# Wide self-attention: the relative-bias table from 64 products over near and far keys, the later-key mask as a row of the table, spread by VectorE and ScalarE

### Which function is being tuned?

```python
def _L0_attn_ref(x, Wq, Wkv, Wout, bout, rel_emb):    # x: (128, 64, 128), 16 heads of 64, one key/value head
    q = (x @ Wq).reshape(B, N, h, dh).transpose(0, 2, 1, 3) * scale
    kv = x @ Wkv
    k, v = (kv[..., :dh], kv[..., dh:])
    sim = jnp.einsum('bhid,bjd->bhij', q, k)
    rel_pos = pos[None, :] - pos[:, None]
    rp_bucket = _relative_position_bucket(rel_pos)    # 32 buckets of the distance back
    bias = rel_emb[rp_bucket]
    sim = sim + bias.transpose(2, 0, 1)[None] * bias_scale
    sim = jnp.where(causal, -jnp.finfo(sim.dtype).max, sim)     # causal: the key lies later than the query
    attn = jax.nn.softmax(sim, axis=-1)
    out = jnp.einsum('bhij,bjd->bhid', attn, v)
    return out.reshape(B, N, h * dh) @ Wout + bout
```

### Which lines change?

The 0/1 table gets a 97th row that is 1 for every later key, and the embedding parts get a 97th row of -1e30, so that the products contain the mask; the causal mask is taken out of the constants. The products change shape: weights of 97x64 write 64 partitions at once (32 for near keys, 32 for far keys), two banks for the two halves of the heads, 64 products in all. Near keys lie on partitions 0 to 31, far keys on 32 to 63, so the spread into a_bias crosses partitions: it is eight instructions on 32 partitions, four on VectorE (the first 32-row group of each sequence, from one bank) and four on ScalarE (the second, from the other bank), in the same step after the tile's own work there. The near copies fill 2 x 8 x 32 key places, the far ones 8 x 32. The first scores wait for all eight. VectorE also writes the row of -1e30 ahead of the products.

```diff
     tok = np.arange(P) % S
     j = np.arange(S)
 
-    put("causal_add", np.where(j[None, 0:32] > (tok % 32)[:, None], np.float32(NEG), np.float32(0)))
-
     n = np.maximum(np.arange(2 * S - 1) - (S - 1), 0)
     nf = np.maximum(n, 1).astype(np.float32)
     large = 16 + (np.log(nf / np.float32(16)) / np.float32(np.log(128 / 16)) * 16).astype(np.int32)
     bucket = np.where(n < 16, n, np.minimum(large, 31))
-    put("toeplitz", np.tile((np.arange(32)[:, None] == bucket[None, :]).astype(np.float32), (3, 1)))
+    later = np.arange(2 * S - 1)[None, :] < S - 1
+    put("toeplitz", np.concatenate([np.tile(np.arange(32)[:, None] == bucket[None, :], (3, 1)), later]).astype(np.float32))
 
     dist = tok[:, None] - j[None, :]
     for name, drop in (("mask_global", dist < 0), ("mask_local", (dist < 0) | (dist >= WINDOW))):
...
     k["a_bias"] = early("a_bias", [P, 2, 4, 96])
     k["a_row"] = early("a_row", [P, D])
 
-    k["toeplitz"] = early("toeplitz", [96, 2 * S - 1], BF16)
-    k["rel_parts"] = early("rel_parts", [96, HEADS], BF16)
+    k["toeplitz"] = early("toeplitz", [97, 2 * S - 1], BF16)
+    k["rel_parts"] = early("rel_parts", [97, HEADS], BF16)
 
 
     temp, _, _ = allocator(nc, first, "prep")
...
             heads = tensor[:, t, :, :, :].rearrange("p e c j -> p (e c) j")
             return heads[:, :, 32:ROW] if kind else heads[:, :, 0:32]
 
+        def bias_places(b, half):
+
+            rows = slice(64 * b + 32 * half, 64 * b + 32 * half + 32)
+            places = k["a_bias"][rows, :, :, :].rearrange("p e c (n j) -> p (e c) n j", j=32)
+            return places[:, :, 0:3:2, :], places[:, :, 1, :]
+
+        def bias_sums(half, far):
+
+            sums = ss[32 * far:32 * far + 32, half, 0:256].rearrange("p (j h) -> p h j", h=8)
+            return sums if far else bcast(sums, 2, 2)
+
         with nc.Block() as block:
             @block.sync
             def _(sp):
...
                     after(pe, kv_done, t)
                     after(pe, biased, t, 1)
                     if t == 0:
-                        pe.wait_ge(bias_ready, 3)
+                        pe.wait_ge(bias_ready, 8)
                     gate(k, pe)
                     for c in range(4):
                         for late in range(2):
...
                 def relative_bias(t, ring):
                     if t == 0:
                         pe.wait_ge(toeplitz_done, 1)
-                        pe.wait_ge(rel_steps, 6)
-                        for jj in range(32):
-                            for far in range(2):
-                                for g in range(4):
-                                    first, at, heads = S - 1 - jj + 32 * far, 256 * far + 8 * jj, 8 * (g % 2)
-                                    last = pe.matmul(ss[g * 32:g * 32 + 32, 0, at:at + 8], k["toeplitz"][:, first:first + 32],
-                                                     k["rel_parts"][:, heads:heads + 8], start=True, stop=True)
+                        pe.wait_ge(rel_steps, 7)
+                        for e in range(2):
+                            for jj in range(32):
+                                last = pe.matmul(ss[0:64, e, 8 * jj:8 * jj + 8], k["toeplitz"][:, S - 1 - jj:S + 63 - jj],
+                                                 k["rel_parts"][:, 8 * e:8 * e + 8], start=True, stop=True)
                         last.then_inc(bias_psum, 1)
 
 
...
                     after(act, o_psum, t)
                     act.activation(oT[:, t % 2, :, :].rearrange("p (h c) (b i) -> p b h c i", h=2, b=2),
                                    oo[:, :, 0:256].rearrange("p (b h) (c i) -> p b h c i", h=2, c=4), ACT.Copy).then_inc(o_done, 1)
+
+
+                def spread_bias(t, ring):
+                    if t == 0:
+                        act.wait_ge(bias_psum, 1)
+                        for b in range(2):
+                            near, far = bias_places(b, 1)
+                            act.activation(near, bias_sums(1, 0), ACT.Copy, scale=float(DH) ** 0.5).then_inc(bias_ready, 1)
+                            act.activation(far, bias_sums(1, 1), ACT.Copy, scale=float(DH) ** 0.5).then_inc(bias_ready, 1)
 
 
                 def weights_parts(t, ring):
...
                 act.preload_act_table_set("exp_and_others")
                 act.wait_ge(constants_loaded, 16)
                 act.activation(toe[:, :], const(k, "toeplitz"), ACT.Copy).then_inc(toeplitz_done, 1)
-                skewed(act, NT, [(1, apply), (1, high_parts), (2, turned), (5, exponent), (3, queries(0)), (2, reorder), (3, key_value), (3, queries(1)), (7, outT),
+                skewed(act, NT, [(1, apply), (1, high_parts), (2, turned), (5, exponent), (3, queries(0)), (2, reorder), (2, spread_bias), (3, key_value), (3, queries(1)), (7, outT),
                                  (0, weights_parts)], 8)
 
             @block.vector
...
                         return
                     dve.wait_ge(rel_loaded, 48)
                     by_parity = rel[:, :].rearrange("p (h c e) -> p h e c", h=2, e=2)
-                    dve.tensor_copy(parts3[0][:, :].rearrange("p (h e c) -> p h e c", h=2, e=2), by_parity).then_inc(rel_steps, 1)
+                    dve.tensor_copy(parts3[0][0:96, :].rearrange("p (h e c) -> p h e c", h=2, e=2), by_parity).then_inc(rel_steps, 1)
                     dve.wait_ge(rel_steps, 1)
                     dve.tensor_tensor(remainder[0][:, :].rearrange("p (h e c) -> p h e c", h=2, e=2), by_parity,
-                                      parts3[0][:, :].rearrange("p (h e c) -> p h e c", h=2, e=2), ALU.subtract).then_inc(rel_steps, 1)
+                                      parts3[0][0:96, :].rearrange("p (h e c) -> p h e c", h=2, e=2), ALU.subtract).then_inc(rel_steps, 1)
                     dve.wait_ge(rel_steps, 2)
                     dve.tensor_copy(parts3[1][:, :], remainder[0][:, :]).then_inc(rel_steps, 1)
                     dve.wait_ge(rel_steps, 3)
...
                     dve.wait_ge(rel_steps, 4)
                     dve.tensor_copy(parts3[0][32:64, :], parts3[1][32:64, :]).then_inc(rel_steps, 1)
                     dve.tensor_copy(parts3[0][64:96, :], remainder[1][64:96, :]).then_inc(rel_steps, 1)
+                    dve.memset(parts3[0][96:97, :], DROPPED).then_inc(rel_steps, 1)
 
 
                 def low_parts(t, ring):
...
                 def spread_bias(t, ring):
                     if t == 0:
                         dve.wait_ge(bias_psum, 1)
-                        dve.wait_ge(constants_loaded, 16)
-                        causal = bcast(const(k, "causal_add"), 1, 8)
-                        near, far = (ss[:, 0, 256 * n:256 * n + 256].rearrange("p (j h) -> p h j", h=8) for n in range(2))
-                        heads = k["a_bias"][:, :, :, :].rearrange("p e c j -> p (e c) j")
-                        for at in (0, S):
-                            dve.scalar_tensor_tensor(out=heads[:, :, at:at + 32], in0=near, scalar=float(DH) ** 0.5, in1=causal,
-                                                     op0=ALU.mult, op1=ALU.add).then_inc(bias_ready, 1)
-                        dve.tensor_scalar(heads[:, :, 32:S], far, float(DH) ** 0.5, None, ALU.mult).then_inc(bias_ready, 1)
+                        for b in range(2):
+                            near, far = bias_places(b, 0)
+                            dve.tensor_scalar(near, bias_sums(0, 0), float(DH) ** 0.5, None, ALU.mult).then_inc(bias_ready, 1)
+                            dve.tensor_scalar(far, bias_sums(0, 1), float(DH) ** 0.5, None, ALU.mult).then_inc(bias_ready, 1)
 
 
                 def ffn_weights(t, ring):
```

### Where does the old version spend its time?

One profiled execution on the slowest core, in us unless ns is written; L12 is line 12 of the kernel. 1 busy time (PEld: TensorE's weight loads), 2 busy tenths in 40 slices (PEclk: granted clock), 3 DMA queues, 4 the chain that ended last, 5 costly groups with the idle time before them and its releaser, 6 DMA issues. The chain is left out here.

```text
span 988.2 us, 45528 instructions; the slowest of 8 cores (980.9 to 988.2 us)
## 1 busy us (share of the span) xinstructions
PE 879.1 (89%) x18241; PEld 695.1 (70%) x18241; DVE 809.9 (82%) x1919; ACT 707.6 (72%) x1700; POOL 679.7 (69%) x1154
## 2 busy tenths in 40 slices
PE   4899999999999999778999999999966665998786
PEld 3788999899889898646666666666642224776774
DVE  2787888888888887469999999999978996786784
ACT  3676777777777775258888888888857783665773
POOL 2777788888888876389999999999957413332332
PEclk9999999999999999959999999999989995998897
DMA  3322000000000000000101111111000000000000
GB/s 102 71 63 58 4 25 4 25 4 24 4 25 4 4 4 4 10 20 24 26 22 24 27 22 24 27 23 23 21 2 1 0 1 1 3 3 2 3 4 23
DMA packets 38837, 18.79 MB, mean 19 GB/s; under 512 B 16291, under 2 KB 37990, under 8 KB 38630
## 3 DMA queue, kind: packets, MB, share of 16 engines
q1 hardware_dynamic: 38196, 15.80, 6.7%
q10 hardware_dynamic: 434, 0.07, 0.0%
HBM read 15.34 MB, written 0.52 MB: 16 GB/s over the span
## 5 line engine op out<-in xcount | busy, mean ns | idle before, releaser
L921 POOL TENSOR_TENSOR sa_sc<-sa_sc,sa_rs 128x256 f32<-128x256 f32 (+1 forms) x128 | 103.5, 829 | 53.7 <-DVE sa_rs L840 53.7
L654 PE MATMUL sa_misc<-w_h,sa_oT 128*128 128x128 f32 x1024 | 129.5, 280 | 0.5 <-DVE w_x L846 0.5
L1268 POOL TENSOR_TENSOR ca_sc<-ca_sc,ca_mx 128x1024 f32<-128x1024 f32 x64 | 121.7, 1902 | 4.0 <-DVE ca_mx L1192 3.9
L654 PEld LDWEIGHTS sa_misc<-w_h,sa_oT 128*128 128x128 f32 x1024 | 119.1, 191 | 1.5 <-issue 1.5
L914 POOL TENSOR_TENSOR sa_sc<-sa_sc,sa_mx 128x256 f32<-128x256 f32 (+1 forms) x128 | 104.7, 838 | 7.5 <-DVE sa_mx L828 7.5
L603 PE MATMUL sa_qq<-sa_xT,w_a_wq 128*128 128x128 f16 x1536 | 108.7, 221 | 1.1 <-ACT sa_qT L714 1.1
L603 PEld LDWEIGHTS sa_qq<-sa_xT,w_a_wq 128*128 128x128 f16 x1536 | 97.1, 101 | 2.4 <-issue 1.4
L714 ACT ACTIVATE sa_qT<-sa_qq 128x512 f32<-128x512 f32 x128 | 76.1, 595 | 22.6 <-PE sa_qq L603 22.6
L1187 DVE TENSOR_TENSOR ca_sc<-ca_ss,ca_mask 128x1024 f32<-128x1024 f32 x64 | 77.7, 1213 | 9.9 <-PE ca_ss L1055 9.9
L1091 PE MATMUL ca_pp<-w_constant,ca_sc 128*128 128x128 f32 x512 | 84.0, 288 | 0.7 <-ACT ca_pt L1150 0.7
L1150 ACT ACTIVATE ca_pt<-ca_pp 128x512 f32<-128x512 f32 x128 | 76.1, 598 | 8.7 <-PE ca_pp L1091 5.7
(11 more groups left out here) (342 smaller groups left out, 2418.9 us busy)
## 6 DMA issues: line engine op xcount, KB each, us to landing
ca_contextT<-in_ctx_dram SPq DMA_DIRECT2D x64, 64.0 KB, 2.6
w_x<-in_x_dram SPq DMA_DIRECT2D x7, 512.0 KB, 4.4
ca_mask<-in_mask_BxSxS_ff_dram SPq DMA_DIRECT2D x64, 32.0 KB, 1.8
w_h<-in_L_attn_Wq_dram SPq DMA_DIRECT2D x1, 512.0 KB, 4.0
w_h<-in_L_attn_Wout_dram SPq DMA_DIRECT2D x1, 512.0 KB
raw_x_wq<-in_L_xattn_Wq_dram SPq DMA_DIRECT2D x1, 512.0 KB
raw_x_wk<-in_L_xattn_Wk_dram SPq DMA_DIRECT2D x1, 512.0 KB
raw_x_wv<-in_L_xattn_Wv_dram SPq DMA_DIRECT2D x1, 512.0 KB
```

What stands on the lines that cost most here:

```text
L654: last = pe.matmul(y_psum_at, oT[:, s, c, :], k["a_wo"][:, c, :], start=c == 0, stop=c == 7)
L921: pool.tensor_tensor(v, v, bcast(rs[:, t % 2, late, :], 2, 32 + 32 * late), ALU.mult).then_inc(prob_done, 1)
L1268: pool.tensor_tensor(sc[:, ring % 4, :, :], sc[:, ring % 4, :, :], bcast(mx[:, s, :], 2, S), ALU.subtract).then_inc(shifted, 1)
```

### How fast was the old version?

| | us |
|---|---|
| median of 3 runs (986.35 to 988.19) | 988.11 |
| the profiled execution: its own time | 990.0 |
| its span on the slowest core, core 7 (all cores: 980.9 to 988.2) | 988.2 |
| TensorE busy on core 7 | 879.1 (89%) |
| VectorE busy | 809.9 (82%) |
| ScalarE busy | 707.6 (72%) |
| GpSimd busy | 679.7 (69%) |

### What was expected?

It took the pipeline's filling, where TensorE seemed to pause for its instructions behind the input loads, as the bound; first keys at 15.7 instead of 17.8 us meant 2.1 us less, carried through to 986.0 us, range 983.5 to 988.5 us.

### Faster or slower?

The kernel needs nearly the same time, 0.32% more.

The kernel with the change takes 991.51 us and the kernel before 988.11 us (medians of 15 runs each); the ratio is 1.0032, 95% interval 1.0021 to 1.0044. It is slower by about 3.2 us. The medians are over all runs; the ratios leave out the runs in which the cores of a die showed a lower clock and took some per cent longer.

What follows compares the result with a forecast made beforehand.

Steps and rivals of the forecast that it cites:

- The pause of 5.36 us in the old products would fall away: Pipeline fill: TensorE's 5.36 us stand after 218 of 256 products falls outside the table or vanishes, with 384 instructions fewer.
- 64 products in about 1 us: Table products at the start: the 64 new products take TensorE about 1 us at the old density or less.
- ScalarE's four copies put 2.0 us onto the chain of the first tiles: After ScalarE's two reorders, to 12.6 us: four spreading copies, 0.60 or 0.38 us each, about 2.0 us, to 14.6.
- First keys at 15.7 us instead of 17.8: Tile 0's first keys' product: starts at 15.7 us instead of 17.8, after about 1.1 us of tile 1 work.
- The lead carries through to the end, since each later step is chained to this one: From the start to the kernel's end: the 2.1 us gained on core 7, the slowest, stays in the total time.
- The strongest case against: First tiles' scores: the pause shifts there, costing 5.4 us, with copies adding 2.0 us; about 990.3 us, slower given 0.10.

### Why was the prediction wrong?

It forecast 986.0 us, 0.2% faster, and the kernel is 0.32% slower, outside the range of 983.5 to 988.5 us.

- **The pause of 5.36 us in the old products would fall away: right.** TensorE had 384 instructions less to read there, and no pause is left before 29 us. With the product count alone changed, tile 0's scaling of scores came at 19.8 us on average over the cores, against 22.7 and 21.5 us in two executions of the old start, so 1.7 to 2.9 us earlier.
- **64 products in about 1 us: wrong, without effect.** They took 3.55 us, from 8.06 to 11.61 us, and VectorE's low part of tile 0 ended at 11.78 us anyway.
- **ScalarE's four copies put 2.0 us onto the chain of the first tiles: right.** They were busy 1.91 us, from 12.35 to 14.34 us; with the count changed and these copies left out, the way from tile 0's low part to the first keys was 1.94 us shorter, and tile 0's scaling 2.2 us earlier, than in the full change.
- **First keys at 15.7 us instead of 17.8: 15.63 us on the slowest core, in part by luck.** That core was the earliest of the eight (15.63 to 17.02 us, mean 16.18), and 17.80 us was a late one before (16.46 to 18.25 us, mean 17.35). So the gain of 2.1 us was 1.2 us on average, and at tile 0's scaling 0.7 us (22.0 against 22.7), less than the 1.2 us by which two executions of the old start differ.
- **The lead carries through to the end, since each later step is chained to this one: this step failed.** The pause was not a matter of the products; it belongs to the end of a block of 256 instructions, of which TensorE's stream has one every 256. Taking 384 away, a block and a half, moved all later ends by half a block against the program, and now one falls on the 42nd product of tile 2's scores, just when two loads of 512 KB have kept the next block's packet waiting until 29.2 us. Six of eight cores paused there, for 0.5 to 1.6 us, and on four of them the granted clock was 0.60 or 0.61 over 4.3 us after it; ahead of tile 14's values a pause of 1.75 us on core 1 is followed by 4.4 us at 0.61. TensorE is what this stage waits for (busy 8.40 of 8.40 us from 90.0 us on), so both come out at the end: from tile 0's scaling to tile 19's the change takes 111.3 us, the kernel before 108.7 us.
- **The strongest case against was the right one in kind:** the pause shifted into the first tiles' scores, priced at 990.3 us and given a chance of 0.10. It counted one pause of 5.4 us at full length, and the runs show several short ones, some with slow matmuls behind them. Its sum is also slightly off: the pause kept and 2.0 us of copies added to 988.1 us make 990.1 us.

The main cause of the loss is thus where block boundaries meet loads, and it was shown by itself. The changed kernel with 64 idle products in a wait (half a block, boundaries back at their old places) took 0.9998 (0.9984 to 1.0012) of the time before; with 128 (a whole block, boundaries left where the change put them) it took 1.0025 (1.0014 to 1.0036), and tile 0's scaling started at 22.0 us in both. These 2.7 us are most of the loss of 3.2 us. That large loads are what makes such a boundary cost was shown too: in the changed kernel with eight loads moved to later tiles the pause in tile 2's scores was gone on all cores, at the same boundary; the whole took 1.0049 (1.0032 to 1.0067) all the same, as the moved loads met later boundaries. Without the loss the change comes out even, not faster: at tile 0 the start gains 1.7 to 2.9 us and the copies on ScalarE take about 2 us of it.

The Trainium skill, in "Runtime: NRT & Kernel Launch", section "Instruction fetch mechanics", says that an engine's instructions are refilled in blocks of 16 KiB, 256 instructions, while it runs the block before, and calls the cost of crossing a boundary mostly hidden. The block size agrees with the spacing of the pauses here. Hidden it is at most boundaries; with loads under way it cost up to 2.4 us in tile 2's scores and 5.36 us at the start, and there the measurement decides. Of the clock, the Trainium skill, in "TensorE: Matmul & The Clock Gate", section "What's actually happening", says that it goes by how busy the array has been; the 0.61 behind a pause of 1.28 us on core 1 agrees, while in the kernel with 128 idle products a pause of 1.05 us on core 2 left the queries behind it at 0.83 us.

How much is the pause and how much the clock can be told roughly at tile 2. From tile 0's scaling to tile 3's the change took 14.8 and 14.9 us on the two cores without a pause, 15.8 and 16.3 us on those that paused for 0.46 and 0.74 us, and 17.1 to 17.8 us on the four that paused for 1.0 to 1.6 us and then had the clock at 0.60 or 0.61. In the kernel with 128 idle products four cores paused for 1.05 us and kept the clock at 1.00; they took 16.3 to 16.8 us. Set beside the 17.1 us of the core that paused for 1.01 us, this gives an estimate of 0.3 to 0.8 us for the slow clock.

Open: why the loads end earlier on some cores. The two cores that did not pause at tile 2 had the next block's packet at 28.03 and 28.18 us, the others at 29.12 to 30.81 us, but no run set the cause apart. Nor was the time followed behind this stage. At its end (VectorE's last residual, mean over cores) the change is 1.2 us behind. Over the whole kernel the mean over the cores was 985.6 us in the timed runs of the change (those that the ratios use) against 982.8 and 983.4 us in two sets of such runs of the kernel before, and the slowest core's excess over that mean was 3.7 us against 3.2 and 2.8 us. With 64 and with 128 idle products the means were 983.7 and 984.9 us and the excesses 2.1 and 3.4 us, so about half of the 2.7 us between them is that the pauses strike some cores and the slowest one counts.

### What carries over to other kernels?

An "issue" pause (one without a wait that the profile shows) at a fixed distance in instructions (here 256) is the instruction stream, not the line where it stands; taking instructions out moves it, and all those behind it, to other places. Before a gain at the start is booked to the end, look where the moved boundaries fall against large loads, and on which engine's path. To tell such a shift from the change's own cost, add a few idle instructions in a known wait: half a block against a whole one gives two kernels that differ in nothing but idle instructions.

### What did the hardware show that was not expected?

- A pause of TensorE of 1.28 us was followed by 4.3 us at a mean granted clock of 0.61, and so it was behind pauses of 1.01, 1.23 and 1.56 us on three other cores (0.60); behind 0.46 and 0.74 us on two more, and behind 1.05 us on four cores in the kernel with 128 idle products, it stayed at 1.00. In the fill of the pipeline, up to about 22 us, the clock column reads 1.00 although twelve query products take 1.47 to 1.49 us, as they do behind the pause; there the durations tell the pace.
- 64 products with weights of 97x64 and 8 moving columns took 3.55 us, 55 ns each; 64 with weights of 96x128 (in the kernel before with the count alone changed) took 1.85 us, 29 ns each; the old ones of 96x32, four partition groups in turn, 9 ns each (218 in 1.94 us). Rows and columns differ together, so which of them does it was not separated.
- Instruction packets of 16,384 bytes came behind loads already under way: with the change, on core 1, none came in 24 to 29 us while 1.01 MB landed, the next was there 4.5 us after TensorE had entered the block before it, and 0.8 us after it with those loads moved away; TensorE went on about 1.5 us after the packet was there (30.1 to 31.61 us).
